# Attention: the first batch projected behind its own norm, two of its tiles split by VectorE, and parts stored three times

### Which function is being tuned?

```python
x = x + _L0_attn_ref(_layernorm(x), ...)
x = x + _L0_ffn_ref(_layernorm(x), ...)
x = x + _L1_attn_ref(_layernorm(x), ...)
x = x + _L1_ffn_ref(_layernorm(x), ...)

def _L1_attn_ref(x, Wq, bq, Wk, bk, Wv, bv, Wo, bo):
    h, g = (8, 4)            # 8 KV heads, 4 query heads on each
    d = e // (h * g)         # 8
    q = x @ Wq.T + bq
    k = x @ Wk.T + bk
    v = x @ Wv.T + bv
    ...
    q = _rope(q)
    k = _rope(k)
    att = jnp.einsum('bghqd,bhkd->bghqk', q, k) / jnp.sqrt(d)
    att = jnp.where(causal, att, -jnp.inf)
    att = jax.nn.softmax(att, axis=-1)
    y = jnp.einsum('bghqk,bhkd->bghqd', att, v)
    return y.reshape(b, t, e) @ Wo.T + bo
```

### What was edited?

The first batch is projected, taken and split right behind its own norm, ahead of the norms of batches 1 to 3 (`layer_norm` gets a hook `behind` for each of its four engines; two are shown). GpSimd splits only the first tile of queries of that batch, VectorE the keys and the second tile of queries. GpSimd's memsets move behind the reciprocal roots of the first two batches or later. For every batch the parts are stored three times, one store for each copy, so that keys come with one load and each tile of queries with one, of 72 rows each, without broadcast. In the first batch each of these loads is issued as soon as its own stores have landed, keys first. The banks of the first projections move, and GpSimd's bias addition to x waits for the last normalisation.

```diff
-    def vector(dve, before=lambda b: None):
+    def vector(dve, before=lambda b: None, behind=lambda b: None):
...
             normalise(b)
+            behind(b)
...
-    def tensor(pe):
+    def tensor(pe, behind=lambda b: None):
...
             last.then_inc(turned, 1)
+            behind(b)
...
+        ln_xn = sem("ln_xn")
...
-        QK_LOADS = 2 + PARTS
+        QK_LOADS = 3
...
-        SPLIT = 4
+        SPLIT, M_SPLIT = 5, 4
+        V_INITS, KEYS_INITS = 4, 5
...
-        first_banks = [banks[n] for n in (0, 1, 2, 3, 4, 5, 6)]
+        first_banks = [banks[n] for n in (2, 3, 4, 5, 6, 7, 0)]
...
+        def split_job(b, pair):
...
+            return 1 + (b - 1) * PAIRS + pair if b else 0
...
             def store_parts(b, pair):
-                sp.wait_ge(split, (b * PAIRS + pair + 1) * SPLIT)
-                there = ins["k_parts"][b % 2] if pair == 1 else ins["q_parts"][b % 2, pair // 2]
-                sp.dma_start(there.rearrange("a r t -> r a t"), parts[:, pair]).then_inc(parts_written, 16)
+                if b == 0 and pair:
+                    sp.wait_ge(first_split, pair * SPLIT)
+                else:
+                    sp.wait_ge(split, (split_job(b, pair) + 1) * SPLIT)
+                for copy in range(PARTS):
+                    there = ins["k_parts"][b % 2, :, copy] if pair == 1 else ins["q_parts"][b % 2, pair // 2, copy]
+                    sp.dma_start(there.rearrange("a r t -> r a t"), parts[:, pair]).then_inc(parts_written, 16)
...
             def load(b):
...
-                sp.wait_ge(parts_written, 16 * PAIRS * (b + 1))
-                for k in range(PARTS):
-                    sp.dma_start(kp[b % 2][k * PARTS * HD:(k + 1) * PARTS * HD],
-                                 ins["k_parts"][b % 2, k].rearrange("(d h) t -> d h t", d=HD)[:, 0:KVH, :].rearrange("d h t -> d (h t)")
-                                 .unsqueeze(0).broadcast_to((PARTS, HD, KVH * T))).then_inc(qk_loaded, 16)
+                sp.wait_ge(parts_written, 16 * PARTS * PAIRS * (b + 1))
+                load_keys(b)
...
-                    half = HEADS // 2
-                    sp.dma_start(qp[b % 2][0:ROWS, t_ * half:(t_ + 1) * half, :],
-                                 ins["q_parts"][b % 2, t_].rearrange("a (d h) t -> (a d) (h t)", d=HD)
-                                 .unsqueeze(0).broadcast_to((PARTS, PARTS * HD, half * T))).then_inc(qk_loaded, 16)
+                    load_queries(b, t_)
...
+            def load_keys(b):
+                sp.dma_start(kp[b % 2][0:ROWS].rearrange("p h t -> p (h t)"),
+                             ins["k_parts"][b % 2].rearrange("k q (d h) t -> (k q d) (h t)", d=HD)[:, 0:KVH * T]).then_inc(qk_loaded, 16)
...
+            def load_queries(b, t_):
+                half = HEADS // 2
+                sp.dma_start(qp[b % 2][0:ROWS, t_ * half:(t_ + 1) * half, :].rearrange("p h t -> p (h t)"),
+                             ins["q_parts"][b % 2, t_].rearrange("c a (d h) t -> (c a d) (h t)", d=HD)).then_inc(qk_loaded, 16)
...
             def take_maxima(u):
...
-            for pair in range(PAIRS):
-                store_parts(0, pair)
-            load(0)
+            store_parts(0, 1)
+            sp.wait_ge(inits, KEYS_INITS)
+            sp.wait_ge(parts_written, 16 * PARTS)
+            load_keys(0)
+            for n, pair in enumerate((0, 2)):
+                store_parts(0, pair)
+                sp.wait_ge(parts_written, 16 * PARTS * (n + 2))
+                load_queries(0, n)
...
-            ln_tensor(pe)
-            pe.wait_ge(loaded, ALL_LOADED)
+            def first_projections(b):
+                if b == 0:
+                    pe.wait_ge(loaded, ALL_LOADED)
+                    pe.wait_ge(ln_stored, CK * (B * 2 + 1))
+                    for n in range(NPROJ):
+                        project(0, n, first_banks[n])
+            ln_tensor(pe, first_projections)
...
-            for n in range(NPROJ):
-                project(0, n, first_banks[n])
...
             def rotate(b, pair):
-                slot, done = (b * PAIRS + pair) % 2, (b * PAIRS + pair) * SPLIT
+                job = split_job(b, pair)
+                slot, done = job % 2, job * SPLIT
...
-                nc.gpsimd.tensor_tensor(whole, whole, rest, ALU.add).then_inc(rotated, 1)
-                pool.wait_ge(rotated, b * PAIRS + pair + 1)
+                nc.gpsimd.tensor_tensor(whole, whole, rest, ALU.add).then_inc(split, 1)
+                pool.wait_ge(split, done + 1)
...
-                    pool.wait_ge(parts_written, 16 * PAIRS * b)
+                    pool.wait_ge(parts_written, 16 * PARTS * PAIRS * b)
...
-            for k in range(2):
-                nc.gpsimd.memset(kp[k][:], 1.0).then_inc(inits, 1)
-                nc.gpsimd.memset(v[k][:], 0.0).then_inc(inits, 1)
-            pool.wait_ge(inits, 4)
-            for k in range(2):
-                nc.gpsimd.memset(v[k][:, :, :, HD:HD + 1], 1.0).then_inc(inits, 1)
-            ln_gpsimd(pool)
-            for pair in range(PAIRS):
-                rotate(0, pair)
+            def between(b):
+                if b == 1:
+                    for k in range(2):
+                        nc.gpsimd.memset(v[k][:], 0.0).then_inc(inits, 1)
+                    pool.wait_ge(inits, 2)
+                    for k in range(2):
+                        nc.gpsimd.memset(v[k][:, :, :, HD:HD + 1], 1.0).then_inc(inits, 1)
+                    nc.gpsimd.memset(kp[0][:], 1.0).then_inc(inits, 1)
+                    rotate(0, 0)
+            ln_gpsimd(pool, between)
+            nc.gpsimd.memset(kp[1][:], 1.0).then_inc(inits, 1)
+            pool.wait_ge(ln_xn, B * 3)
...
-                    if b * PAIRS + pair >= 2:
-                        dve.wait_ge(split, (b * PAIRS + pair - 1) * SPLIT)
-                    last = nc.vector.scalar_tensor_tensor((tb if n % 2 else ta)[:, (b * PAIRS + pair) % 2, :], bank[:], bias[:, pair, n % 2:n % 2 + 1],
+                    job = split_job(b, pair)
+                    if job >= 2:
+                        dve.wait_ge(split, (job - 1) * SPLIT)
+                    half = (tb if n % 2 else ta)[:, job % 2, :] if b or pair == 0 else first_halves[pair][n % 2]
+                    last = nc.vector.scalar_tensor_tensor(half, bank[:], bias[:, pair, n % 2:n % 2 + 1],
...
-                    dve.wait_ge(inits, INITS)
+                    dve.wait_ge(inits, V_INITS)
...
-            ln_vector(dve)
-            dve.wait_ge(loaded, ALL_LOADED)
-            for n in range(NPROJ):
-                take(0, n, first_banks[n])
+            first_halves = {1: (ta[:, 1, :], tb[:, 1, :]), 2: (sums[:, 0, :], sums[:, 1, :])}
...
+            def first_rotate(pair):
+                whole, rest = first_halves[pair]
+                done = (pair - 1) * SPLIT
+                dve.wait_ge(rope, (pair + 1) * 2)
+                nc.vector.tensor_tensor(whole, whole, rest, ALU.add).then_inc(first_split, 1)
+                dve.wait_ge(first_split, done + 1)
+                nc.vector.tensor_copy(parts[:, pair, 0, :], whole).then_inc(first_split, 1)
+                dve.wait_ge(first_split, done + 2)
+                nc.vector.tensor_tensor(rest, whole, parts[:, pair, 0, :], ALU.subtract).then_inc(first_split, 1)
+                dve.wait_ge(first_split, done + 3)
+                nc.vector.tensor_copy(parts[:, pair, 1, :], rest).then_inc(first_split, 1)
+                dve.wait_ge(first_split, done + 4)
+                nc.vector.tensor_tensor(parts[:, pair, 2, :], rest, parts[:, pair, 1, :], ALU.subtract).then_inc(first_split, 1)
...
+            def first_parts(b):
+                if b == 0:
+                    dve.wait_ge(loaded, ALL_LOADED)
+                    for pair in range(PAIRS):
+                        for n in (2 * pair, 2 * pair + 1):
+                            take(0, n, first_banks[n])
+                        if pair:
+                            first_rotate(pair)
+                    take(0, 2 * PAIRS, first_banks[2 * PAIRS])
+            ln_vector(dve, behind=first_parts)
...
-    for name, shape in (("q_parts", (2, 2, 3, P, T)), ("k_parts", (2, 3, P, T))):
+    for name, shape in (("q_parts", (2, 2, 3, 3, P, T)), ("k_parts", (2, 3, 3, P, T))):
```

More of the change, by code:

```diff
@@ L86, in vector, with gpsimd @@
             normalise(b)
-    def gpsimd(pool):
+            behind(b)
+    def gpsimd(pool, behind=lambda b: None):
         nc.gpsimd.memset(half[:], -0.5).then_inc(const, 1)
@@ L106, in tensor, with scalar @@
             last.then_inc(turned, 1)
-    def scalar(act):
+            behind(b)
+    def scalar(act, behind=lambda b: None):
         for b in range(B):
@@ L1480, in attention @@
         loaded, bo_added, inits = sem("at_loaded"), sem("at_bo_added"), sem("at_inits")
-        projected, rope, rotated, split = sem("at_projected"), sem("at_rope"), sem("at_rotated"), sem("at_split")
+        projected, rope, split, first_split = sem("at_projected"), sem("at_rope"), sem("at_split"), sem("at_first_split")
```

(25 more changed lines are left out.)

### Where does the old version spend its time?

How to read it: one execution, slowest core, us unless ns; L and a number is a source line. 1 busy time by engine, 2 the same in 40 slices (tenths; PEclk the granted TensorE clock), 3 DMA queues, 4 the chain that set the end, 5 groups by cost and what they waited for, 6 DMA issues and landing times. The chain is left out here.

```text
span 3233.7 us, 61656 instructions
## 1 busy us (share of the span) xinstructions
PE 2849.6 (88%) x17732; PEld 1831.9 (57%) x17732; DVE 2188.4 (68%) x5572; ACT 1398.2 (43%) x4007; POOL 1765.7 (55%) x4471
## 2 busy tenths in 40 slices
PE   4399999999999999999999999999639928999988
PEld 3266666666666666666666666666425514444345
DVE  4477878888788788887888878787571217556521
ACT  2254545555545555455555555554221103455621
POOL 1577777777777777777777777777001043320000
PEclk8699999999999999999999999999859958999989
DMA  1122121221212212212122121221020011010000
GB/s 65 29 59 54 42 63 48 51 57 40 63 50 52 57 39 60 53 44 60 43 62 53 44 59 43 62 53 27 22 76 0 20 50 52 32 42 39 2 1 26
DMA packets 256222, 145.35 MB, mean 45 GB/s; under 512 B 219020, under 2 KB 229260, under 8 KB 254988
## 3 DMA queue, kind: packets, MB, share of 16 engines
q1 hardware_dynamic: 254700, 140.16, 16.3%
q10 hardware_dynamic: 1152, 0.69, 0.1%
HBM read 116.52 MB, written 23.86 MB: 43 GB/s over the span
## 5 line engine op out<-in xcount | busy, mean ns | idle before, releaser
L881 POOL TENSOR_TENSOR gd_tmp<-gd_W,gd_dg 128x60 f32<-128x60 f32 (+24 forms) x1984 | 547.8, 276 | 301.7 <-DMA gd_dg<-lt_blocks 149.6
L884 POOL TENSOR_TENSOR gd_W<-gd_W,gd_tmp 128x60 f32<-128x60 f32 (+24 forms) x1984 | 562.2, 283 | 157.5 <-POOL gd_tmp L881 2.0
L477 PE MATMUL bank<-xnT,gd_wvz 128*128 128x512 f32 x1024 | 483.4, 595 | 17.3 <-DMA gd_wvz<-in_w_vz 14.3
L920 DVE SCALAR_TENSOR_TENSOR gd_cvv<-bank,gd_cw,gd_cvv 128x511 f32<-128x511 f32 (+2 forms) x384 | 285.4, 743 | 67.3 <-ACT gd_cvv L726 64.9
L920 DVE SCALAR_TENSOR_TENSOR gd_kq<-bank,gd_cw,gd_kq 128x511 f32<-128x511 f32 (+2 forms) x384 | 287.2, 749 | 44.4 <-ACT gd_kq L721 33.6
L465 PE MATMUL bank<-xnT,gd_wkq 128*128 128x512 f32 x512 | 261.4, 642 | 59.0 <-DVE gd_zs L943 38.0
L1805 DVE TENSOR_REDUCE at_mx<-bank 128x1 f32<-128x512 f32 (+3 forms) x352 | 208.4, 637 | 125.0 <-PE bank L1590 114.3
L477 PEld LDWEIGHTS bank<-xnT,gd_wvz 128*128 128x128 f32 x1024 | 184.8, 191 | 151.5 <-issue 141.0
L514 PE MATMUL bank<-gd_wo,gd_gated 128*128 128x256 f32 x1040 | 260.2, 384 | 1.7 <-DVE x L1006 0.9
L1686 ACT ACTIVATE at_prob<-bank 128x512 f32<-128x512 f32 x320 | 180.3, 596 | 119.2 <-PE bank L1606 58.2
L792 ACT ACTIVATE gd_qss<-bank,gd_gt 128x128 f32<-128x128 f32 x384 | 119.9, 363 | 234.4 <-PE bank L595 234.4
(11 more groups left out here) (198 smaller groups left out, 6276.2 us busy)
## 6 DMA issues: line engine op xcount, KB each, us to landing
gd_gm<-decay_rows SPq DMA_DIRECT2D x64, 512.0 KB, 3.7
gd_dg<-lt_blocks SPq DMA_DIRECT2D x256, 128.0 KB, 2.7
at_qp<-q_parts SPq DMA_DIRECT2D x8, 1152.0 KB
gd_wvz<-in_w_vz SPq DMA_DIRECT2D x16, 512.0 KB, 4.0
lt_blocks<-gd_Nt SPq DMA_DIRECT2D x256, 32.0 KB, 1.7
xt_blocks<-gd_W SPq DMA_DIRECT2D x256, 32.0 KB, 2.0
gd_XTa<-xt_blocks SPq DMA_DIRECT2D x256, 32.0 KB, 2.1
spl_basis<-in_spl_basis SPq DMA_DIRECT2D x16, 320.0 KB, 2.9
```

Source lines behind the costliest of these rows:

```text
L477: last = nc.tensor.matmul(PJ[m % 2][:], wvz[:, c, m * D:(m + 1) * D], xnT[:, c, b * T:(b + 1) * T], start=(c == 0), stop=(c == CK - 1))
L881: nc.gpsimd.tensor_tensor(part, W[:, 0:rows, s:s + 1].broadcast_to((P, rows, cols)), dg[:, s:s + 1, s + 1:].broadcast_to((P, rows, cols)), ...
L884: last = nc.gpsimd.tensor_tensor(W[:, 0:rows, s + 1:], W[:, 0:rows, s + 1:], part, ALU.add)
L920: return nc.vector.scalar_tensor_tensor(dst[:, s:], bank[:, 0:T - s], cw[b][:, n, k:k + 1], dst[:, s:], ALU.mult, ALU.add)
```

### How long did it take before?

| | before |
|---|---|
| median of 3 runs | 3229.71 us (3223.51 to 3233.84) |
| the profiled execution | 3235.75 us, its span 3233.7 us |
| mean granted TensorE clock in it | 0.944 |
| busy: TensorE, VectorE, ScalarE, GpSimd | 88%, 68%, 43%, 55% of the span |
| attention, from its first norm to the first score | 2580.5 to 2672.6 us |

### Faster or slower?

Run time went down by 1.4%.

| | before | with the change |
|---|---|---|
| median of 5 runs each | 3233.84 us (3223.51 to 3241.41) | 3181.20 us (3179.76 to 3189.26) |
| ratio to before | | 0.9858, 95% interval 0.9838 to 0.9879 |
| the profiled execution | 3235.75 us, span 3233.7 us | 3179.76 us, span 3178.0 us |
| attention begins (load of its first weights is issued) | 2580.53 us | 2570.07 us |
| first score, counted from there | 92.1 us | 57.1 us |

A forecast was written before the change was run, and what follows sets the result against it. The prediction took the opening of attention, where TensorE waits for the query loads, as the bound: 51 us less there and 1 or 2 us in later batches, 3229.7 - 52 = 3178 us, between 3167 and 3192.

The forecast's parts named there:

- What bound the opening: Opening of attention: TensorE's first score product waits 54.9 us for the load of the queries, starting at 2672.6 us.
- Loads left to three engines by the broadcast: Query and key loads before: the three-fold broadcast leaves 2.95 MB to three of 16 engines, 40 us.
- 4 to 6 us for each load of queries: Query loads in the opening: 72 separate rows spread over most of 16 engines, 4 to 6 us each, before over 30.
- Stores and loads landing at 34.5 to 41.5 us after the start: First batch's stores and loads run beside the norms, tile by tile, and land between 2615 and 2622 us.
- The bias addition as what the first maximum waits for: GpSimd's bias addition, 8.8 us after the norms, ends at 2623 us; the first maximum has to wait for it.
- Earlier projection and VectorE's splits: First batch: transposed tile at 2589.5, first take about 4 us later, takes and splits about 12.5 us, until 2606.
- 1 or 2 us in later batches: Later batches: faster loads may return 1 or 2 us to the maxima that queue behind them.
- The additional stores holding the queue: Every batch: 24 additional stores, 2.5 us each, cost 60 us, time 3238 us; chances 0.02 same, 0.02 slower.

### Why the prediction's total was right and its opening was not

The prediction gave 3178 us; the change took 3181.20 us, 0.9858 (0.9838 to 0.9879) of the kernel before. The main cause is the opening of attention, in which TensorE waited for the first queries: 92.1 us before, 57.1 us with the change. The second is the rest of attention, 11.1 us shorter. The prediction had put 51 us on the opening and 1 or 2 us on the rest: the first is 16 us too much, the second 9 to 10 us too little. That the total came so near is luck, as the errors had opposite signs.

1. **What bound the opening: right.** The first score waited 54.9 us for the queries before, and 15.6 us with the change.

2. **Loads left to three engines by the broadcast: right.** Before, the loads kept 0.19 of 16 engines busy (3) at 81 GB/s; with all stores issued ahead of them, loads of 72 rows kept 0.76 busy (12) at 177 GB/s. The Trainium skill, "DMA: Bandwidth & Descriptors", section "Why a DMA increments its semaphore by 16 and not by 1", has a transfer use the largest number of engines up to 16 that divides the slowest dimension of both sides: 3 for a leading broadcast of three, 12 for 72 rows. The traces agree with both. Three copies in DRAM are not needed for that: with the queries stored once and three loads of 24 rows for each tile, the first score came at 54.8 us.

3. **4 to 6 us for each load of queries: wrong, a term sized by the engines alone.** The last tile of queries took 8.9 us in the opening of the change. With the same 1.18 MB moved three ways, 128 partitions took 429 GB/s, partitions 0 to 63 took 221 and partitions 0 to 71 took 197, the last two with 16 and 12 engines busy. The Trainium skill, "SBUF — State Buffer", section "Door 1: The DMA port swizzle", says that partitions 0 to 63 reach only 8 of 16 ports, with about 218 GB/s as their limit; the measured 221 lies within 2% of it. Of the 72 rows 64 lie in partitions 0 to 63, but that does not give the whole loss: if only these 64 rows counted, at 221 GB/s, all 72 would come at about 249 GB/s (an estimate from these runs), and 197 was measured, with 12 engines for 16. What takes the rest stays open.

4. **Stores and loads landing at 34.5 to 41.5 us after the start: wrong, and only in part for that reason.** The last load ended at 57.1 us, 15.6 us behind the latest time forecast, and 3 to 5 us of that are the last load's 8.9 us for 4 to 6. The rest is the path ahead of it. The last tile was split at 27.9 us, but its three stores were issued at 37.0 us, when those of the first tile had landed, and took 11.2 us more beside the load of the first tile, until 48.2 us. The prediction had stores and loads run beside the norms and gave this chain no time of its own. Nor is it enough to take the load out of the stores' way: with all stores ahead of the query loads they landed at 40.4 us, the two loads then needed 15.5 us, one behind the other, and the first score came only 1.2 us earlier.

5. **The bias addition as what the first maximum waits for: wrong, though the start of the chain was well read.** First transposed tile at 8.4 us for 9.0 predicted, first take at 12.4 for about 13, but the last norm at 39.5 for 33.5 and the bias at 48.4 for 42.5. Of these 6 us, takes and splits are 3 (they ended at 28.3 us for 25.5) and the norms behind them 3 (11.1 us for 7.9), as one of their instructions took 3.53 us instead of 0.41 beside a memset of GpSimd. The loads ended 8.7 us behind the bias, so this lateness cost nothing.

6. **Earlier projection and VectorE's splits.** With the new order alone (first batch projected, split and loaded early, but with the stores and broadcast loads of before) the opening fell by 18.7 us; with the threefold stores and loads of 72 rows alone, in the order of before, by 18.6 us. Giving VectorE's two splits back to GpSimd moved the first score by 1.8 us only: the stores of the last tile were issued at 39.7 us, where the change could issue them only at 37.0 us. So the earlier start counts, and the splits hardly do.

7. **1 or 2 us in later batches: too small.** Before, TensorE waited three times for maxima behind the loads, 7.1 us in all, and the granted clock then stood at 0.50 for about 7, 7 and 3.5 us. With the threefold stores and loads of 72 rows put alone into the kernel before, the waits were gone and the rest of attention was 16.1 us shorter; with the new order alone it had 8.0 us of waits and was as long as before (1.0 us longer). In the profiled execution of the change it is only 11.1 us shorter. There TensorE ran at a granted clock of 0.50 from 2659 to 2675 us in the first batch, some 17 us. The other kernels have this stretch too, with about 10 us in most of them and in the one before. In the executions with the new transfers the rest of attention goes with its length: 399 to 401 us with 10 us of it, 404 with 17, and 406 with 24, with all stores ahead of the query loads. Why its length differs stays open.

8. **The additional stores holding the queue, the way to no gain: it did not happen.** A store of 384 KB lands in 3.4 us at the median where it took 2.5, and the batches with their stores are shorter, not longer.

### What carries over to other kernels?

Multiply the DMA share by 16 to see how many engines a load uses, and take a leading small dimension out of it; then ask which partitions it lands in, before taking the rate of one engine times the engines, and give the stores ahead of it a time of their own. A slow background load can cost where it is not waited for itself: here small transfers behind it in the queue stalled TensorE, and its granted clock stood at 0.50 behind each stall. Where one wait ends an opening, work that is brought forward ahead of it (here the splits) counts only as far as the transfers behind it can start earlier.

### What did the runs show of the hardware that was not expected?

- 128 partitions took 429 GB/s, 64 partitions 221 GB/s with as many engines busy.
- One VectorE instruction on 128x256 elements took 3.53 us where its median is 0.41 us, while GpSimd's memset of 3.61 us ran. Before the change, with no memset beside these instructions, the longest was 0.41 us. The first line below gives shortest, median and longest in ns, the others that one instruction and the memset:

```profile
L79 DVE TENSOR_SCALAR ln_xn<-x,ln_mv,ln_rstd x64: 396/407/3529, 15.5 to 3038.8; 128x256 f32<-128x256 f32 x64
...
2605.09 3.53 DVE L79 TENSOR_SCALAR ln_xn<-x,ln_mv,ln_rstd 128x256 f32<-128x256 f32 x1
...
2604.87 3.61 POOL L1791 MEMSET at_kp<- 75x4096 bf16 x1
```

The memset began 0.2 us ahead of it and both ended within 0.2 us of each other. The Trainium skill, "SBUF — State Buffer", section "SBUF: two separate sides", calls the port pair that the two share an exclusive lock: of a GpSimd instruction and a VectorE instruction that needs this pair, the one that starts first has it for its whole length. These lines agree.
